# Probabilities turned by VectorE in 32x32 blocks and DMAs instead of by TensorE

## The diff under test

The two halves of `prob` become the probabilities (half 0) and a buffer `blocks` (half 1). After the exponential of a head, VectorE transposes each 32x32 block of it into `blocks`, laid out chunk by head by query within a partition. SyncE then issues 16 DMAs per step, each from 32 partitions to 32 partitions, with pieces of 128 floats, which put the blocks where a full transposition has them, in `pt_lo`, a single buffer of all five tiles. ScalarE makes the high part from it, in three buffers, and VectorE subtracts in place. TensorE no longer turns probabilities. The division by the sums moves behind the values: the reciprocals go through a small DRAM table to all partitions, and VectorE multiplies the output of the values by them in two halves, from which the high and low parts are made. The order of the loop's work changes on every engine. A move waits for all four block transpositions of its step and for the values of the step before; the next writes of `blocks` and the high parts wait for the whole move.

The core of the diff:

```diff
+            def move_blocks(i):
+
+                sp.wait_ge(blocked, 4 * i + 4)
+                if i:
+                    sp.wait_ge(pv_done, (KT + 1) * i)
+                for a in range(4):
+                    for c in range(4):
+                        sp.dma_start(pt_lo[c * SQ:(c + 1) * SQ, :, a * P:(a + 1) * P].bitcast(F32),
+                                     blocks[a * SQ:(a + 1) * SQ, :, :, :].rearrange("p (j c) h q -> p j c (h q)", c=4)[:, :, c, :]
+                                     ).then_inc(pt_in[i % 4], 16)
+
+            def store_inv(i):
+                sp.wait_ge(inverted, i + 1)
+                sp.dma_start(inv_tab[i % 2], inv[:, :]).then_inc(inv_stored, 16)
+
+            def load_inv(i):
+
+                sp.wait_ge(inv_stored, 16 * (i + 1))
+                if i:
+                    sp.wait_ge(o_scaled, 2 * i)
+                sp.dma_start(inv_wide[:, :], inv_tab[i % 2].rearrange("q h -> (q h)").unsqueeze(0).broadcast_to([P, DM])).then_inc(inv_wide_in, 16)
...
+                load_inv(i - 1)
+                if cur:
+                    move_blocks(i)
+                    store_inv(i)
...
-            def hi(i, j, out):
-
-                act.wait_ge(turned, turn_of(i, j) + 1)
-                act.activation(out, ps[:, BANK_T + j % 2, :], ACT.Copy).then_inc(hi_done, 1)
+            def hi(i, j):
+
+                v = tile(i, j)
+                if j == 0:
+                    wait_moved(act, i - 1)
+                if v >= HI_BUFFERS:
+                    act.wait_ge(pv_done, v - HI_BUFFERS + 1)
+                act.activation(pt_hi[v % HI_BUFFERS][:, :], pt_lo[:, j, :].bitcast(F32), ACT.Copy).then_inc(hi_done, 1)
+
...
-            def lo(i, j, out, hi_part):
-
-                dve.wait_ge(hi_done, turn_of(i, j) + 1)
-                dve.tensor_tensor(out, ps[:, BANK_T + j % 2, :], hi_part.bitcast(F32), ALU.subtract).then_inc(lo_done, 1)
+            def lo(i, j):
+
+                v = tile(i, j)
+                dve.wait_ge(hi_done, v + 1)
+                dve.tensor_tensor(pt_lo[:, j, :], pt_lo[:, j, :].bitcast(F32), pt_hi[v % HI_BUFFERS][:, :].bitcast(F32),
+                                  ALU.subtract).then_inc(lo_done, 1)
+
...
-            def invert(i, h):
+            def block_turn(i, h):
+
                 dve.wait_ge(expd, 4 * i + h + 1)
+                if h == 0 and i:
+                    wait_moved(dve, i - 1)
+                dve.transpose(blocks[:, :, h, :], prob[:, 0, h, :].rearrange("p (c k) -> p c k", k=SQ)).then_inc(blocked, 1)
+
+            def invert(i):
+                dve.wait_ge(expd, 4 * i + 4)
                 if i:
-                    dve.wait_ge(normed_1, i)
-                dve.reciprocal(inv[:, h:h + 1], den[:, h:h + 1]).then_inc(inverted, 1)
-
-            def normalise(i, h):
-
-                p = i % 2
-                invert(i, h)
-                dve.wait_ge(inverted, 4 * i + h + 1)
-                dve.tensor_scalar(prob[:, p, h, :], prob[:, p, h, :], inv[:, h:h + 1], None, ALU.mult).then_inc(normed, 1)
+                    dve.wait_ge(inv_stored, 16 * i)
+                dve.reciprocal(inv[:, :], den[:, :]).then_inc(inverted, 1)
+
+            def scale(i, g):
+
+                if g == 0:
+                    dve.wait_ge(pv_done, (KT + 1) * i)
+                    dve.wait_ge(inv_wide_in, 16 * i)
+                    if i > 1:
+                        dve.wait_ge(o_hi_done, 2 * i - 2)
+                heads = slice(2 * g, 2 * g + 2)
+                dve.tensor_tensor(ot[:, :].rearrange("p (h a q) -> p a h q", h=QPK, a=4)[:, :, heads, :],
+                                  ps[:, BANK_O, :].rearrange("p (a h q) -> p a h q", h=QPK, a=4)[:, :, heads, :],
+                                  inv_wide[:, :].rearrange("p (a q h) -> p a h q", h=QPK, a=4)[:, :, heads, :], ALU.mult).then_inc(o_scaled, 1)
+
+            def output_lo(i):
+                dve.wait_ge(o_hi_done, 2 * i)
+                dve.tensor_tensor(ot_lo[:, :], ot[:, :], ot_hi[:, :].bitcast(F32), ALU.subtract).then_inc(o_lo_done, 1)
 
...
             for i, cur, nxt in steps():
                 n = i + 1
-                lo(i, 1, pt_lo[1][:, :], pt_hi[1][:, :])
                 if cur:
-                    masked_max(i, 0)
-                    normalise(i, 0)
+                    for h in range(QPK):
+                        masked_max(i, h)
+                    block_turn(i, 0)
+                lo(i, 0)
+                lo(i, 1)
+                if cur:
+                    block_turn(i, 1)
                 if nxt:
                     cos_q(n)
-                lo(i, 2, pt_lo[0][:, :], pt_hi[0][:, :])
                 if cur:
-                    masked_max(i, 1)
-                    masked_max(i, 2)
-                lo(i, 3, pt_lo[1][:, :], pt_hi[1][:, :])
+                    block_turn(i, 2)
+                lo(i, 2)
+                lo(i, 3)
+                lo(i, 4)
                 if cur:
-                    invert(i, 1)
-                    masked_max(i, 3)
-                lo(i, 4, pt_lo[0][:, :], pt_hi[0][:, :])
-                if cur:
-                    normalise(i, 2)
-                    normalise(i, 3)
-                dve.wait_ge(o_hi_done, i)
-                dve.tensor_tensor(ot_lo[:, :], ps[:, BANK_O, :], ot_hi[:, :].bitcast(F32), ALU.subtract).then_inc(o_lo_done, 1)
+                    block_turn(i, 3)
+                scale(i, 0)
+                scale(i, 1)
                 if nxt:
                     rotate_k(n)
-                    lo(i, QUERIES, qt_lo[:, :], qt_hi[:, :])
+                if cur:
+                    invert(i)
+                output_lo(i)
+                if nxt:
                     cached_keys(n)
-                if cur:
-                    lo(n, 0, pt_lo[0][:, :], pt_hi[0][:, :])
-                if nxt:
                     new_keys(n)
+                    queries(n)
...
 
-            def turn(i, j, blocks):
-
-                no = turn_of(i, j)
-                pe.wait_ge(lo_done, no if i == 0 else no - 1)
-                bank = BANK_T + j % 2
-                for n, block_ap in enumerate(blocks):
-                    ins = pe.transpose(ps[:, bank, n * P:n * P + P], block_ap, ident)
-                ins.then_inc(turned, 1)
-
-            def turn_probs(i, j):
-
-                if j == 0:
-                    pe.wait_ge(normed, 3 * i)
-                    pe.wait_ge(normed_1, i)
-                turn(i, j, [prob[:, (i - 1) % 2, h, j * P:j * P + P] for h in range(QPK)])
-
...
             for i, cur, nxt in steps():
                 n = i + 1
-                turn_probs(i, 1)
                 if cur:
-                    scores(i, 0)
+                    for h in range(QPK):
+                        scores(i, h)
                 if nxt:
                     project_q(n)
                 values(i, 0)
-                turn_probs(i, 2)
-                if cur:
-                    scores(i, 1)
                 values(i, 1)
-                turn_probs(i, 3)
-                if cur:
-                    scores(i, 2)
-                values(i, 2)
-                turn_probs(i, 4)
-                if cur:
-                    scores(i, 3)
                 if nxt:
                     project_kv(n)
-                values(i, 3)
-                values(i, 4)
+                for j in range(2, KT + 1):
+                    values(i, j)
                 if nxt:
+                    turn_cache(n)
                     turn_q(n)
-                    turn_cache(n)
                     pe.wait_ge(kv_copied, n + 1)
-                elif not cur:
+                elif i > 1:
                     pe.wait_ge(summed, i - 1)
                 pe.wait_ge(w_lo_done, i + 7 if nxt else CHUNKS)
-                if cur:
-                    turn_probs(n, 0)
-                pe.wait_ge(o_hi_done, i)
-                output_hi(group_at(i - 1))
+                pe.wait_ge(o_hi_done, 2 * i - 1)
+                output_hi(group_at(i - 1), 0)
                 if nxt:
                     turn_new(n)
+                pe.wait_ge(o_hi_done, 2 * i)
+                output_hi(group_at(i - 1), 1)
                 pe.wait_ge(o_lo_done, i)
                 output_lo(group_at(i - 1)).then_inc(o_done, 1)
 
```

More of the change, by code:

```diff
@@ L66 @@
 C_ALL = C_KEY + CACHE
-QUERIES = 5
 def build(nc, t):
@@ L408, in widen_gates, with front @@
                     wk.gate[:, :, :].unsqueeze(3).broadcast_to([P, SEQS, EXP, RANK])).then_inc(wk.gates_wide, 1)
-BANK_S, BANK_T, BANK_O, BANK_P = 0, 4, 6, 7
-BANK_KC, BANK_KN = 0, 1
+SQ = 32
+BLOCKS = KEYS // SQ
+HI_BUFFERS = 3
+BANK_S, BANK_Q, BANK_O, BANK_P = 0, 5, 6, 7
+BANK_KN = 1
 SPARE = slice(KEYS // 2, KEYS // 2 + P)
 LATE = (4, 6, 4, 6)
-def front(nc, t, ps, cst, ones, prob, w_hi, w_lo, first, second_lo, x1_split, rope_tab, mask_tab, att):
+def front(nc, t, ps, cst, ones, prob, w_hi, w_lo, first, second_lo, x1_split, rope_tab, mask_tab, inv_tab, att):
     ident, iota = cst[:, C_ID:C_ID + P], cst[:, C_IOTA:C_IOTA + EXP]
@@ L475, in front @@
```

(171 more changed lines are left out.)

36 lines of the change are left out of this document (15 added, 21 removed).

## The computation

```python
scores = jnp.einsum('bqhd,bkhd->bhqk', q, k_all) * SCALE      # q, k normed and rotated
scores = jnp.where(valid[:, None, None, :], scores, -1e+30)
probs = jax.nn.softmax(scores, axis=-1)                       # over 640 keys
o = jnp.einsum('bhqk,bkhd->bqhd', probs, v_all)
o = o.reshape(bsz, seqlen, HQ * D)
return jnp.einsum('bse,de->bsd', o, Wo)
```

## Baseline

| what | value |
|---|---|
| runs, us | 1269.03, 1278.67, 1281.44 |
| profiled execution, its own time | 1269.7 us |
| its span | 1267.9 us |
| granted TensorE clock, mean | 0.996 |
| PE / DVE / ACT / POOL busy, share of the span | 98% / 74% / 66% / 67% |
| busy from 620 to 780 us, of 160.0 us | PE 160.00, DVE 124.15, ACT 116.45, POOL 115.94 |
| mean busy share of the 16 DMA engines in that stretch | 0.33 |
| from issue to landing, a store of 256 KB in 512-byte pieces (x_split<-split_hi), median | 2.7 us |

### Its profile

One profiled execution on the slowest core, in us unless ns is written; L12 is line 12 of the kernel. 1 busy time (PEld: TensorE's weight loads), 2 busy tenths in 40 slices (PEclk: granted clock), 3 DMA queues, 4 the chain that ended last, 5 costly groups with the idle time before them and its releaser, 6 DMA issues. The chain is left out here.

```text
span 1267.9 us, 22288 instructions
## 1 busy us (share of the span) xinstructions
PE 1236.6 (98%) x7280; PEld 1072.1 (85%) x7280; DVE 933.2 (74%) x2078; ACT 842.8 (66%) x2121; POOL 849.0 (67%) x987
## 2 busy tenths in 40 slices
PE   5998999999999999999999999999999999999988
PEld 3777888888888888888888888888888888888867
DVE  6465677777777777777777777777777777777744
ACT  4235677777777777777777777777777777777620
POOL 4465877777777777777777777777777777777312
PEclk9998999999999999999999999999999999999999
DMA  7354333233333323333333333332333333242051
GB/s 269 105 159 152 116 121 118 94 114 117 125 125 117 112 97 117 121 125 123 119 103 102 119 124 125 122 118 93 114 117 125 125 118 112 95 154 76 9 137 67
DMA packets 76803, 149.08 MB, mean 118 GB/s; under 512 B 10768, under 2 KB 31632, under 8 KB 76432
## 3 DMA queue, kind: packets, MB, share of 16 engines
q1 hardware_dynamic: 64400, 114.09, 26.4%
q0 software_dynamic: 12288, 33.57, 8.6%
HBM read 136.61 MB, written 11.01 MB: 116 GB/s over the span
## 5 line engine op out<-in xcount | busy, mean ns | idle before, releaser
L620 POOL DMA_INDIRECT kv<-in_kv,rows x256 | 256.0, 1000 | 68.1 <-issue 50.4
L924 DVE CUSTOM_DVE_ANT_0 prob<-ps,mask,r_q 128x640 f32<-128x640 f32 x256 | 225.1, 880 | 73.6 <-PE ps L233 73.4
L740 ACT ACTIVATE prob<-prob,least 128x640 f32<-128x640 f32 x256 | 211.3, 825 | 99.9 <-DVE least L924 99.9
L736 ACT ACTIVATE pt_hi<-ps 128x512 fp32r<-128x512 f32 x320 | 191.7, 599 | 125.8 <-PE ps L1150 125.8
L914 DVE TENSOR_TENSOR pt_lo<-ps,pt_hi 128x512 fp32r<-128x512 f32 x320 | 220.1, 688 | 58.0 <-ACT pt_hi L736 58.0
L1150 PE MATMUL ps<-cst,prob 128*128 128x128 f32 x1280 | 192.3, 273 | 1.3 <-DVE prob L940 1.0
L1150 PEld LDWEIGHTS ps<-cst,prob 128*128 128x128 f32 x1280 | 157.3, 140 | 36.3 <-issue 1.3
L231 PE MATMUL ps<-kt_hi,qt_hi 128*128 128x320 f32 x512 | 178.4, 349 | 1.7 <-DVE kt_lo L970 1.6
L233 PE MATMUL ps<-w_hi,xs 128*128 128x512 f32 x496 | 167.8, 338 | 0.0
L232 PE MATMUL ps<-w_lo,xs 128*128 128x512 f32 x496 | 167.8, 338 | 0.0
L231 PE MATMUL ps<-w_hi,xs 128*128 128x512 f32 x496 | 167.4, 337 | 0.0
(11 more groups left out here) (232 smaller groups left out, 2837.4 us busy)
## 6 DMA issues: line engine op xcount, KB each, us to landing
xs<-x_split SPq DMA_DIRECT2D x62, 512.0 KB, 3.8
mask<-mask_tab SPq DMA_DIRECT2D x64, 320.0 KB, 4.8
w_raw<-in_att_w SPq DMA_DIRECT2D x61, 320.0 KB, 2.9
rope<-rope_tab SPq DMA_DIRECT2D x64, 256.0 KB, 4.5
kv<-in_kv,rows POOLq DMA_INDIRECT x256, 2.9
prob<-in_att_w SPq DMA_DIRECT2D x2, 1280.0 KB, 7.5
mask_tab<-mask_part SPq DMA_DIRECT2D x8, 320.0 KB, 2.6
x_half<-in_x SPq DMA_DIRECT2D x2, 1024.0 KB, 8.3
```

The source lines that it names most:

```text
L620: pool.indirect_dma_start(kv[p][:, j, :], None, t["kv"], bass.IndirectOffsetOnAxis(ap=rows[p][:, j:j + 1], axis=0)).then_inc(kv_in[p], 16)
L736: act.activation(out, ps[:, BANK_T + j % 2, :], ACT.Copy).then_inc(hi_done, 1)
L740: act.activation(prob[:, i % 2, h, :], prob[:, i % 2, h, :], ACT.Exp, bias=least[:, h:h + 1], scale=-1.0, accum_out=den[:, h:h + 1]).then_ ...
L924: dve.tensor_tensor_reduce(prob[:, p, h, :].rearrange("p (a k) -> p a k", a=2), ps[:, BANK_S + 2 * (h % 2):BANK_S + 2 * (h % 2) + 2, 0:KEY ...
```

## Expected

The prediction took a loop through the DMAs as the new bound: 9 us of move plus 7 us of VectorE, 16.3 us a step with handshakes, about 45 us less over 63 steps: 1228 us, range 1150 to 1345 us.

## On the chip

New time over old: 1.202, so slower.

The kernel takes 1531.29 us (median of four runs, 1526.49 to 1534.59) against 1273.85 us before: ratio 1.202, 95% interval 1.196 to 1.209. A step of the loop grew from 17.0 us to 20.84 us.

The account below looks back on a forecast made before the run.

Parts of the forecast that it names:

- A loop through the DMAs is the new limit: Loop of the kernel: move, then VectorE, nothing double-buffered; 9 + 7 is 16.0 us a step, 16.3 us with handshakes.
- A move takes about 9 us: SyncE's DMAs: 16 issues of about 0.42 us are 6.7 us, plus 2.7 us of landing, partly overlapped.
- The slower case named in the prediction: Moves take 12 us, by dearer issues or shared DMA engines: step 19 us, about 1395 us; slower by over 1%: 0.29.
- After the move 7 us of VectorE: VectorE after landing: four transpositions (3.0 us), five low parts (3.2 us) and the cosine product (0.7 us), about 7 us.
- In the time of the move VectorE has about 8.8 us of other work: VectorE during the 9 us move: scaling, keys, queries, output and four masked maxima, about 8.8 us, little slack left.
- The turning is 3.0 us of TensorE a step: TensorE in the loop: turning probabilities is 192.3 us, 3.0 us a step; at most 140 to 190 us to win.
- VectorE's work stays at 14 to 15 us a step: VectorE loses three normalisations of 0.70 us, gains four transpositions of 0.75 us; with output scaling, 14 to 15 us a step.

## Looking back

### Why the prediction was wrong

The prediction was 1228 us, faster, with 1345 us as the upper end; the kernel takes 1531 us.

**The main cause is the move of the blocks.** In each step 16 DMAs go out on one queue at 0.65 us each. Issuing takes 10.75 us and the landing another 2.4 us; nothing is double-buffered, so VectorE's next transpositions and ScalarE's high parts wait for the whole move, and the next move waits for them. With 4 of the 16 DMAs (three quarters of the probabilities are then not moved) the kernel takes 1320 us, so 211 of the 257 us lost are theirs. Most of it is the issuing: with 5 of the DMAs issued by ScalarE beside SyncE's 11, all data moved, the kernel takes 1359 us. The transport has a smaller share: with 1024 pieces instead of 2560 in the same 16 DMAs the issuing stays at 10.6 us, the landing falls to 1.8 us, and the kernel takes 1456 us. A second buffer, which would let the move overlap the stretch behind it, was not tried.

Point by point:

- *A loop through the DMAs is the new limit.* Right, and right in its shape: the move, then a stretch of VectorE, one behind the other (TensorE's chain through that stretch, as long as VectorE's, was not in it). It was forecast as 9 + 7 us and measures 13.0 + 7.9 us.
- *A move takes about 9 us: 16 issues at 0.42 us and part of the landing.* This is the term that failed: a move takes 13.2 us. The 0.42 us came from stores of another shape, some of which start 0.41 us apart; but even of them the three that were read hold the queue 0.51, 1.13 and 0.73 us. One of the 16 DMAs holds the queue 0.60 us in the median, and the next follows 0.05 us later. The 2.4 us of landing lie wholly behind the last issue. The slower case named in the prediction, a 12 us move by dearer issues and a step of 19 us (1395 us), is the one that came, and harder. No row priced this shape, so nothing spoke for giving it the smaller chance.
- *After the move 7 us of VectorE.* 7.3 us in a step with the clock at full, 7.9 us on average. A transposition of 640 elements is 0.834 us, not 0.75, and the low parts are 0.80 us on average, not 0.65. But VectorE is only one of two chains there: with the transpositions halved the kernel still takes 1493 us, since VectorE then waits for TensorE's values and the low parts grow.
- *In the time of the move VectorE has about 8.8 us of other work, so little slack is left.* Measured are 9.8 us from scaling to the end of the fourth maximum, more than the forecast 9 us of a move. With 4 of the 16 DMAs, where no move is waited for, this path holds the step: 17.5 us, already 0.5 us over the old kernel. So even with 9 us for the move a win was not to be had.
- *The turning is 3.0 us of TensorE a step, 140 to 190 us to win.* Too high by about two. 192.3 us was busy time, which counts the overlapping tails of pipelined matmuls; from the start of four turns to the start of the next matmul are 0.36 us, 1.8 us for the five groups of a step. In the old kernel with three quarters of the turning left out a step falls by 1.1 us, and the time by 54 to 64 us. The kernel before the change:

```profile
700.73 0.60 PE L1150 MATMUL ps<-cst,prob 128*128 128x128 f32 x4
701.09 0.39 PE L231 MATMUL ps<-kt_hi,qt_hi 128*128 128x320 f32 x1
```

- *VectorE's work stays at 14 to 15 us a step.* It rose from 13.2 us (324.88 us of 420 at 17.0 us a step) to about 16.3 us (391.58 us of 420 at 17.5 us, with 4 of the 16 DMAs, where it waits for no move). More than half of the rise is in instructions that were there before: in that kernel the five low parts take 0.885 us each instead of 0.688, and one product for the keys 1.07 us instead of 0.35, together 1.7 us a step.

So the account of a step is 17.0 us, less about 1.5 us for the turning, plus about 2.0 us for the new order and VectorE's longer work, plus 3.4 us that go with the moves: 20.9 us. The split of the first two is an estimate, since the turning was only taken out by three quarters. Over 63 steps the 3.84 us are 242 us, of 265 us between the two profiled executions. The rest lies outside the loop, 11 us ahead of it and 12 us behind, and is not shown to be the change's: variants of the changed kernel with the same work up to there start their first copy of the value output at 140.5 to 148.9 us, this kernel at 148.6 us, and the old kernel with fewer turns has 7 us more ahead of its loop and 9 us more behind it than the old kernel itself.

The granted clock fell too, from 0.996 to 0.939 on average. In this kernel it is a consequence of the moves. Of its 23 falls to half (1.2 GHz) between 200 and 1000 us, 22 come in or right behind a wait of TensorE, 1.5 to 4.1 us long, for the high part of moved blocks, as here (the other one behind a wait of 1.9 us for the value output). With 4 of the 16 DMAs, or with the DMAs on two queues, it is back at 0.988 and 0.989.

```profile
708.30 0.48 PE L1273 MATMUL ps<-pt_hi,v_hi 128*128 128x512 f32 x1 [2.33 <-ACT pt_hi L783]
...
709.00:711.00 2.00, 2.00 (x5) 1.16 (x4) 2.00 (x5) 1.97 (x7) 1.23 (x1) 0.50 0.62 166
```

It is a small part of the loss. The 28 steps with no fall in them take 20.4 us on average, against 20.84 us over all: about 0.4 us a step, 28 us of the kernel (an estimate from these two means), which the account above has mostly under the moves.

### What to carry to other kernels

Price a move by small DMAs as the number of DMAs times the queue's time for one of that very shape, plus the landing, and look for where the first reader waits for all of it; the share of the DMA engines (0.65 here) will not show it. A buffer that is neither double nor read piece by piece makes that latency a part of every step, as here, where the 3.1 us of waiting come back in each one. And before giving up a bound that is one full engine for a loop that goes round through several, read what the saved work is worth from the starts of neighbouring instructions, not from busy time.

### What the runs showed of the hardware

- A DMA of 160 pieces of 512 bytes and one of 64 pieces hold SyncE's queue equally long: 0.603 and 0.597 us in the median. ScalarE's queue is held 0.63 us by one of 160 pieces. The Trainium skill, "DMA: Bandwidth & Descriptors", section "Issuing engines are not separate DMA queues", says that issuing on several engines saves only the sequencer's time, usually small against the DMA itself. The first half agrees with the kernel that issues from two queues, where each DMA costs as much as before. "Usually" does not cover this case: the issuing is 10.75 us of a 13.2 us move, and splitting it saved 172 us of the kernel.
- VectorE's instructions that read two operands from SBUF grow beside GpSimd's. In the changed kernel the low part takes 0.65 to 0.69 us in the 156 cases that no instruction of GpSimd overlaps, and up to 1.23 us in the others. The 128-element product for the keys takes 0.33 to 0.37 us in the 12 such cases, and beside GpSimd's subtraction for the values 0.99 us here, up to 1.07; before the change, where the two instructions never met, its median was 0.34 us. The changed kernel, both engines:

```profile
735.73 1.55 POOL L710 TENSOR_TENSOR v_lo<-kv,v_hi 128x640 fp32r<-128x640 f32 x1
...
736.44 0.99 DVE L1036 SCALAR_TENSOR_TENSOR k_a<-kv,rms_k,rope 128x128 f32<-128x128 f32 x1
```

  The product ends at 737.43 us, 0.15 us after GpSimd's instruction. The Trainium skill, "SBUF — State Buffer", section "Who interferes with whom", says that a VectorE instruction with two SBUF inputs contends with a GpSimd instruction that reads SBUF; the trace agrees. Before the change the low part read one operand from PSUM and took 0.676 to 0.694 us in all 320 cases.
- The scaling of 256 elements from PSUM with four dimensions takes 0.61 us in the median, nearly as long as a subtraction of 512 elements from PSUM in a plain row (0.69 us before the change).
